# Attention: the query taps of half units 3 to 7 move from DVE to POOL, one half per head group

## The chip, the cores and the metric

One core of a Trainium2 chip runs the whole program. Its engines each have an instruction queue of their own and meet at semaphores: PE (TensorE, matmuls), DVE (VectorE), ACT (ScalarE), POOL (GpSimd) and SP, which only issues transfers. PSUM holds what PE writes; POOL can't reach it. The metric is the device time of one execution in microseconds.

## The reference, cut to what matters

A layer of attention with a kernel over its scores, then two rounds of a mixture of experts on the same tokens. Only the attention part is touched:

```python
attn = einsum('bhqd,bhkd->bhqk', q, k) * scale          # B=2, H=16, T=1024, hd=16
kernels = softmax(kp.reshape(B, H, 9)).reshape(B * H, 1, 3, 3)
attn0 = where(mask, 0.0, attn)                          # causal
attn = conv(attn0, kernels, padding 1, one 3x3 kernel per head)
p = softmax(where(mask, -inf, attn)); out = p @ v
```

A 3x3 convolution of the scores is a sum over nine taps. The kernel applies three of them (rows i = 0, 1, 2 of the 3x3 kernel, for each column j) to the queries: for each j, the query at t is the sum over i of the tap k[i][j] times the query at t + i - 1. Three such tapped queries are matched with three shifted copies of the keys.

## The kernel before

**Units and halves.** Heads lie in four units of eight heads (u = 0 to 3; 8 x 16 = 128 partitions), and a unit's 1024 queries in two halves of 512. Half n belongs to unit n // 2. A half's tapped queries (`qf`, 128 x 3 x 512, with helpers `q1a`, `q2a`, `q2b`) are made by `taps`, nine instructions on DVE: three `tensor_scalar` products, then six `scalar_tensor_tensor` (product and sum in one). Then ACT rounds them to fp32r in `round_q(n)` (`qhi`), DVE subtracts in `low_parts(n)` (`qlo`), and SP writes both to DRAM (`write_high`, `write_low`; for even n `write_low` also writes the unit's two key parts). The buffers exist once, so taps of a half wait until the low parts of the half before are done. POOL's `prepare(n)` multiplies tapped queries with keys for the masked corner terms, `round_keys(u)` splits the keys, and `own_terms(g)` does four small instructions that the output needs.

**Groups and slots.** The main loop has eight groups (g = 0 to 7) of four heads; a unit has two. Each group has NI = 12 slots: four for the first 512 queries (keys 0 to 3, widths 512, 384, 256, 128), four for the diagonal of the second 512 (the same widths), four full ones. In a slot PE makes scores for two pairs of heads (`scores`, two fp32r matmuls and a mask each) into `spair`, ACT takes exponentials (`exps`), and PE multiplies with the values one slot later (`weigh`). PE can't start a pair's scores before ACT has done that pair's exponentials of the slot before. Between them PE runs "ring" items into three PSUM banks, which DVE empties: score matmuls for the row maxima of the next group (`max`; the lower half from slot 2, the upper from slot 5), transposes (`turn`, `out`), and for odd g the corner sums (`diag`, slots 3 and 9). Every engine's queue is in order, so a wait of PE for a ring item's operand holds the scores behind it.

**Order around the change.** In group g DVE does the taps of half g + 2 in slots 0 to 2 (3 to 5 for g = 0), three instructions a slot between its ring items, and `low_parts` five slots after their start. ACT rounds in slot 3 (6 for g = 0). On SP's queue stand, at the end of a group's round, `write_low(n)`, `write_ao(g, 0)` (after slot 8) and `load_q2(g + 1, 1)`, which waits until all scores of group g are made; then, in the next round, `load_kq1(g + 2)`, which loads keys and high query parts head by head (first needed in slot 2), and `load_q1_high(g + 2)` (needed in slot 5). For odd g `write_high` stands ahead of `load_q1_high`. Half n is loaded two groups after it is made.

Of the kernel before, what the change touches and what calls it, by code (L numbers as in the profile page):

```python
# [23 lines left out]
ALU = mybir.AluOpType  # L24
# [18 lines left out]
NU = 2 * B  # L43
GH = 4
NG = NU * UH // GH
QB = 512
# [49 lines left out]
NI = len(ITEMS)  # L96
# [3 lines left out]
FIRST_HIGH = 12  # L100
FIRST_LEFT = (7, 7, 6)
TAP_AT = 3


def halves_of(g):
    return g + 2 if g + 2 < 2 * NU else None


def later(g):
    return 0 if g else 1  # L110
# [554 lines left out]
def block2(nc, sem, ident, qT, kT, vaug, vaug_t, kerP, consts, khi, klo, K, qs_d, ks_d, vrow_d, ao_d):  # L665
# [3 lines left out]
    with ExitStack() as ctx:  # L669
# [56 lines left out]
        def ucol(t, u, t0, shift):  # L726

            return t[:, u, LPAD + t0 + shift:LPAD + t0 + shift + QB]
# [48 lines left out]
        def _(sp):  # L777
# [84 lines left out]
            load_kq1(1)  # L862
            load_q1_high(1)
            for g in range(NG):
                n = halves_of(g)
                if 1 <= g < NG - 1:
                    load_kq1(g + 1)
                    if g % 2 and n is not None:
                        write_high(n)
                    load_q1_high(g + 1)  # L870
                    if g % 2 == 0 and n is not None:
                        write_high(n)
                if g >= 1:
                    write_ao(g - 1, 1)
                if g + 1 < NG:
                    load_q2(g + 1, 0)
                    load_vprev(g + 1)
                if g == 0:
                    write_high(n)
                if n is not None:  # L880
                    write_low(n)
                write_ao(g, 0)
                if g + 1 < NG:
                    load_q2(g + 1, 1)
            write_ao(NG - 1, 1)
# [3 lines left out]
        @block.gpsimd  # L889
        def _(pool):  # L890
            s = Steps(pool, pool_steps)
            def round_keys(u):

                if u > 1:
                    pool.wait_ge(k_out, 32 * (u - 1))
                nc.gpsimd.tensor_copy(khi[:], kT[:, u, :]).then_inc(khilo_ready, 1)
                pool.wait_ge(khilo_ready, 2 * u - 1)
                nc.gpsimd.tensor_tensor(klo[:], kT[:, u, :], khi[:].bitcast(F32),
                                        ALU.subtract).then_inc(khilo_ready, 1)

            def prepare(n):

                u, half = divmod(n, 2)
                if u:
                    pool.wait_ge(ring_full, ring_index[("diag", u - 1, half)] + 1)
                t0 = half * QB
                pool.wait_ge(taps_done, max(n + 1, 2))
                q_, a1, a2, b2 = tap_buffers(n)
                for kind, terms in enumerate((((q_[:, 0, :], -1), (a1, 0), (a2, 1)),
                                              ((q_[:, 0, :], -2), (q_[:, 1, :], -1), (b2, 0)))):  # L910
                    dp = dprod[:, kind, t0:t0 + QB]
                    s.mark(nc.gpsimd.tensor_tensor(dp, terms[0][0], ucol(kT, u, t0, terms[0][1]), ALU.mult))
                    s.link(nc.gpsimd.tensor_tensor(pa[:], terms[1][0], ucol(kT, u, t0, terms[1][1]), ALU.mult))
                    s.link(nc.gpsimd.tensor_tensor(dp, dp, pa[:], ALU.add))
                    s.link(nc.gpsimd.tensor_tensor(pa[:], terms[2][0], ucol(kT, u, t0, terms[2][1]), ALU.mult))
                    nc.gpsimd.tensor_tensor(dp, dp, pa[:], ALU.add).then_inc(dprod_ready, 1)
                    pool.wait_ge(dprod_ready, 2 * n + kind + 1)

            def own_terms(g):

                b, h0, w = g // 4, GH * (g % 4), g % 2
                pool.wait_ge(e01_ready, g + 1)
                if g >= 2:
                    pool.wait_ge(ao_ready, 2 * (g - 1))
                e = [e01[:, w, k, :, :].unsqueeze(3).to_broadcast([P, TB, GH, HD]) for k in range(2)]
                nc.gpsimd.tensor_tensor(esum[:, w], e01[:, w, 0], e01[:, w, 1], ALU.add).then_inc(own_ready, 1)  # L926
                s.mark(nc.gpsimd.tensor_tensor(own[:, w], vaug_t[:, b * TB:(b + 1) * TB, h0:h0 + GH, 0:HD], e[0],
                                               ALU.mult))
                pool.wait_ge(vprev_in, 16 * (g + 1))
                nc.gpsimd.tensor_tensor(vprev[:], vprev[:], e[1], ALU.mult).then_inc(own_ready, 1)  # L930
                pool.wait_ge(own_ready, 3 * g + 2)
                pool.wait_ge(pool_steps, s.n)
                nc.gpsimd.tensor_tensor(own[:, w], own[:, w], vprev[:], ALU.add).then_inc(own_ready, 1)

            prepare(0)
            prepare(1)
            for g in range(NG):
                n = halves_of(g)
                if n is not None and n % 2 == 0:
                    round_keys(n // 2)  # L940
                own_terms(g)
                if n is not None:
                    prepare(n)

        @block.scalar
        def _(act):
# [41 lines left out]
            for g in range(NG):  # L988
                for i in range(NI):
                    for pair in range(2):  # L990
                        exps(g, i, pair)
                    if i == 0 and g >= 1:
                        turn_out(g - 1, 1)
                    if i == QB // P:
                        turn_out(g, 0)
                    if i == turn_high_at(g):
                        place_max(g, 1)
                        own_exps(g)
                    if i == low_at(g) + 4 and g + 1 < NG:
                        place_max(g + 1, 0)  # L1000
                    if i == TAP_AT * (1 + later(g)) and halves_of(g) is not None:
                        round_q(halves_of(g))
            turn_out(NG - 1, 1)

        @block.tensor
# [109 lines left out]
        def _(dve):  # L1115
# [119 lines left out]
            for it in stage_items(-1, 1)[1:]:  # L1235
                ring_give(it)
            for g in range(NG):
                n, at = halves_of(g), TAP_AT * later(g)
                for i in range(NI):
                    items = stage_items(g, i)  # L1240
                    if i == finish_high_at(g):
                        finish_max(g, 1)
                        own_scores(g)
                    if i == low_at(g) + 3 and g + 1 < NG:
                        finish_max(g + 1, 0)
                    steps = range(3 * (i - at), 3 * (i - at) + 3) if n is not None and 0 <= i - at < 3 else ()
                    for m in range(max(len(items), len(steps))):
                        for it in items[m:m + 1]:
                            ring_give(it)
                        for step in steps[m:m + 1]:  # L1250
                            taps(n, [step])
                    if n is not None and i == at + 5:
                        low_parts(n)
            for it in stage_items(NG, 0):
                ring_give(it)

# [1085 lines left out]
```

## Time and profile before

| | |
|---|---|
| median of 3 runs | 1102.61 us (1100.21 to 1104.45) |
| the profiled execution | 1096.23 us, span 1094.5 us |
| PE busy | 923.3 us, 84% |
| DVE busy | 643.6 us, 59% |
| ACT busy | 420.6 us, 38% |
| POOL busy | 380.9 us, 35% |
| mean granted clock of PE | 0.84 |

The span runs from the first to the last instruction. Busy time is the time in which an engine works on an instruction; PE's is modelled and a busy PE may run at either of its clocks. The granted clock is 1.00 at 2.4 GHz and 0.50 at 1.2 GHz; a value between is a mix of both within the stretch. A row of the view by stretch reads: from:to in us, length, then busy us (and number) of PE, PEld (weight loads), DVE, ACT and POOL, the granted clock, the DMA engines' busy share and their GB/s. In a timeline a row reads: start, duration, engine, line, operation, output<-inputs, number, and in brackets the idle time before it and what ended it. Attention's main loop lies between 164 and 620 us of the span.

### The profile page before, as it was taken

Reading aid. Unit: us, or ns where it says so; the run is one execution under the profiler, and the core shown is the slowest. Engines: PE = TensorE matmul, PEld = TensorE weight load, DVE = VectorE, ACT = ScalarE, POOL = GpSimd, SP = SyncE. Lnnn points to the kernel's source line nnn. Section 1 sums busy time; section 2 is a strip of 40 time slices with the busy share of each in tenths; the row PEclk is TensorE's granted clock in tenths of the full one; section 3 lists DMA queues with packets and bytes.
Section 4 is the critical chain, followed back from the end, with each engine's and each line's share of the span. In section 5 each row is a group of like instructions: output and inputs, shape, how many; then the busy total and the mean of one; then the engine's idle time right before and its main releaser. Section 6 shows DMA issues by size and latency. Waiting matters only on the chain. (4 is left out here: it accounts for less than half of the span.)

```text
span 1094.5 us, 17369 instructions
## 1 busy us (share of the span) xinstructions
PE 923.3 (84%) x5328; PEld 675.2 (62%) x5328; DVE 643.6 (59%) x1752; ACT 420.6 (38%) x739; POOL 380.9 (35%) x411
## 2 busy tenths in 40 slices
PE   4768449899999999999999643699999999999992
PEld 2456236455656565656565333588888888888892
DVE  6851555676668677766482068653646466465434
ACT  0423201233343334343445343255446446544441
POOL 6111290416041522323001100335465454647541
PEclk8777655587888879796999865699999999999997
DMA  7051242125162535444331293122134124414524
GB/s 269 28 164 39 78 153 70 59 103 174 57 204 86 150 102 145 145 117 136 99 96 35 81 341 135 34 88 97 55 121 140 59 68 141 141 54 142 173 68 135
DMA packets 89024, 125.39 MB, mean 115 GB/s; under 512 B 27619, under 2 KB 58086, under 8 KB 88806
## 3 DMA queue, kind: packets, MB, share of 16 engines
q1 hardware_dynamic: 79590, 99.97, 28.7%
q0 software_dynamic: 8832, 24.13, 6.4%
q8 instruction: 52, 0.85, 0.3%
q14 instruction: 38, 0.31, 0.1%
q10 hardware_dynamic: 512, 0.13, 0.1%
HBM read 82.62 MB, written 41.44 MB: 113 GB/s over the span
## 5 line engine op out<-in xcount | busy, mean ns | idle before, releaser
L962 ACT ACTIVATE Pt<-spair 128x1024 f32<-128x1024 f32 (+1 forms) x192 | 154.5, 811 | 283.6 <-PE spair L1070 213.8
L1032 PE MATMUL ring<-K,Q 96*128 96x256 f32 (+3 forms) x377 | 173.9, 487 | 26.0 <-DMA Q<-q_parts_scratch 18.1
L1169 DVE CUSTOM_DVE_ANT_0 ring<-ring,max_mask 128x512 f32<-128x512 f32 (+3 forms) x281 | 141.4, 527 | 57.3 <-PE ring L1032 55.3
L1065 PE MATMUL spair<-Q,K 97*128 97x512 f32 (+3 forms) x384 | 161.9, 422 | 5.8 <-issue 4.1
L1066 PE MATMUL spair<-Q,K 96*128 96x512 f32 (+3 forms) x384 | 150.2, 391 | 0.0
L1696 POOL DMA_INDIRECT y_tokens<-yo,y_row x92 | 97.4, 1059 | 119.5 <-ACT yo L1896 110.7
L1688 POOL DMA_INDIRECT xd<-x_tokens,x_row x92 | 100.8, 1096 | 108.3 <-DVE x_row L2163 81.4
L1032 PEld LDWEIGHTS ring<-K,Q 96*128 96x128 f32 x377 | 89.1, 245 | 73.5 <-DVE mx L1169 34.1
L2283 DVE TENSOR_TENSOR xTlo<-xb,xThi 128x256 fp32r<-128x256 f32 x92 | 39.0, 424 | 151.3 <-ACT xThi L1927 150.9
L926 POOL TENSOR_TENSOR esum<-e 128x32 f32<-128x32 f32 x8 | 2.0, 252 | 304.3 <-ACT e L975 187.4
L1065 PEld LDWEIGHTS spair<-Q,K 97*128 97x128 f32 x384 | 85.5, 223 | 36.1 <-issue 23.5
L1915 ACT ACTIVATE h<-hb 128x512 f32<-128x512 f32 x92 | 55.0, 598 | 106.1 <-PE hb L1800 106.1
L1085 PE MATMUL pv<-Pt,vaug 128*32 128x512 f32 (+3 forms) x768 | 94.2, 574 | 0.1
L1066 PEld LDWEIGHTS spair<-Q,K 96*128 96x128 f32 x384 | 85.5, 223 | 7.5
L1173 DVE TENSOR_REDUCE mx<-ring 128x1 f32<-128x512 f32 x96 | 66.1, 689 | 32.9 <-PE ring L1032 32.5
L1800 PE MATMUL hb<-w1hi,xThi 128*128 x184 | 61.6, 416 | 18.9 <-DVE xTlo L2283 15.9
L1070 PE MATMUL spair<-mask_k,identb 128*128 128x130 bf16 (+2 forms) x288 | 72.5, 252 | 0.0
L1822 PE MATMUL yb<-w2hi,hThi 128*128 x368 | 67.6, 306 | 1.6 <-ACT yo L1896 0.9
L2278 DVE TENSOR_TENSOR hTlo<-tb,hThi 128x512 fp32r<-128x512 f32 x92 | 63.6, 691 | 8.4 <-ACT hThi L1921 3.8
L1896 ACT COPY yo<-yb 128x256 f32<-128x256 f32 x92 | 34.4, 374 | 80.7 <-PE yb L1822 80.7
L1070 PEld LDWEIGHTS spair<-mask_k,identb 128*128 128x128 bf16 x288 | 31.7, 110 | 50.7 <-issue 47.5
L1800 PE MATMUL hb<-w1lo,xThi 128*128 x184 | 59.4, 405 | 0.0
(333 smaller groups left out, 1701.4 us busy)
## 6 DMA issues: line engine op xcount, KB each, us to landing
Q<-q_parts_scratch SPq DMA_DIRECT2D x256, 96.0 KB, 2.2
K<-k_parts_scratch SPq DMA_DIRECT2D x64, 192.0 KB, 3.5
yg<-y_tokens SPq DMA_DIRECT2D x32, 256.0 KB
q_parts_scratch<-qhi SPq DMA_DIRECT2D x8, 768.0 KB, 3.7
q_parts_scratch<-qlo SPq DMA_DIRECT2D x8, 768.0 KB, 3.7
w1lo<-in_w1T SPq DMA_DIRECT2D x8, 512.0 KB, 10.1
w2lo<-in_w2T SPq DMA_DIRECT2D x8, 512.0 KB, 9.7
x_tokens<-xn SPq DMA_DIRECT2D x4, 1024.0 KB, 4.4
```

Of the source, the lines that this page charges most:

```text
L962: nc.scalar.activation(Pt[:, n % 2, 2 * pair:2 * pair + 2, off:QB], spair[pair][:, :, off:QB], ACT.Exp).then_inc(p_ready, 1)
L1032: last = nc.tensor.matmul(bank[:, 0:hi - lo], Q1[0:MROW, slot, qt * P:(qt + 1) * P], K[0:MROW, slot, lo:hi], start=True, stop=True)
L1065: nc.tensor.matmul(bank[:, o:QB], K[:, slot, keys], Q1[:, slot, q0:q1], start=True, stop=False)
L1066: last = nc.tensor.matmul(bank[:, o:QB], K[0:MROW, slot, keys], Q2[:, qb, h, o:QB], start=False, stop=not masked)
L1070: last = nc.tensor.matmul(bank[:, a:b_], identb[:], mask_k[:, ma - kt * P:mb - kt * P], start=False, stop=True)
L1085: last = nc.tensor.matmul(pv[32 * h:32 * h + 32, off:QB], vaug[:, c0:c0 + 32], Pt[:, n % 2, h, off:QB], start=(kt == FIRST_KT[qb]), stop=( ...
L1169: nc.vector.tensor_tensor_reduce(bank[:, 0:width], bank[:, 0:width], max_mask[:, QB - diag:QB - diag + width], 1.0, -BIG, ALU.add, ALU.max ...
L1173: nc.vector.tensor_reduce(mx[:, h, col:col + 1], bank[:, 0:width], X, ALU.max).then_inc(ring_free, 1)
L1688: pool.indirect_dma_start(xd[:, n % XB, :], None, xs_d[ph % B], at, bounds_check=T - 1).then_inc(xd_in[n % XB], 16)
L1696: pool.indirect_dma_start(ys_d[ph % B], at, yo[:, n % SL, :], None, bounds_check=2 * T + NTILE * P - 1).then_inc(y_out[n % SL], 16)
L1800: last = nc.tensor.matmul(hb[n % 2][:], xT[a][:, n % 2, c * P:(c + 1) * P], w1[b_][:, c, bass.ds(at, F)], start=(m == 0), stop=(m == 3 * D ...
L1822: last = nc.tensor.matmul(yb[:], hT[a][:, n % 2, f * P:(f + 1) * P], w2[b_][:, f, bass.ds(at, D)], start=(m == 0), stop=(m == 3 * FC - 1))
```

## The change

DVE keeps the taps of halves 0, 1 and 2. Those of halves 3 to 7 are computed by POOL, which does each product-and-sum as two instructions through the buffer `pa`: nine products and six sums a half, linked by semaphore waits from the second row on. `half_of(g)` takes the place of `halves_of(g)`: group 0 has half 2 (DVE) and, at its end on POOL, half 3; groups 1 to 4 have halves 4 to 7; groups 5 to 7 none. So a half is made up to one group earlier than before, and loaded as before.

ACT's `round_q(3)` stands in slot 0 of group 1, later ones in slot 9 (`ROUND_AT`). `low_parts(3)` stands in slot 1 of group 1, later ones at the end of a group's last slot. On SP's queue `write_high` and `write_low` of a half move behind `write_ao(g, 0)`, directly ahead of `load_q2(g + 1, 1)`; half 3 is written in group 1, its high part ahead of `load_q1_high(2)`. On POOL `round_keys` moves behind `own_terms`.

```diff
-def halves_of(g):
-    return g + 2 if g + 2 < 2 * NU else None
+ROUND_AT = 9
+def half_of(g):
+    return g + 3 if 1 <= g and g + 3 < 2 * NU else None
...
@@ SP
             for g in range(NG):
-                n = halves_of(g)
                 if 1 <= g < NG - 1:
                     load_kq1(g + 1)
-                    if g % 2 and n is not None:
-                        write_high(n)
+                    if g == 1:
+                        write_high(3)
                     load_q1_high(g + 1)
-                    if g % 2 == 0 and n is not None:
-                        write_high(n)
+                if g == 1:
+                    write_low(3)
                 if g >= 1:
                     write_ao(g - 1, 1)
                 if g + 1 < NG:
                     load_q2(g + 1, 0)
                     load_vprev(g + 1)
                 if g == 0:
-                    write_high(n)
-                if n is not None:
-                    write_low(n)
+                    write_high(2)
+                    write_low(2)
                 write_ao(g, 0)
+                if half_of(g) is not None:
+                    write_high(half_of(g))
+                    write_low(half_of(g))
                 if g + 1 < NG:
                     load_q2(g + 1, 1)
@@ POOL
+            def taps(n):
+                u, half = divmod(n, 2)
+                t0 = half * QB
+                pool.wait_ge(qhi_ready, n)
+                pool.wait_ge(qlo_ready, n)
+                q = [ucol(qT, u, t0, i - 1) for i in range(3)]
+                k = [[kerP[:, u, 3 * i + j:3 * i + j + 1] for j in range(3)] for i in range(3)]
+                q_, a1, a2, b2 = tap_buffers(n)
+                mid = {0: (q_[:, 0, :], q_[:, 0, :]), 1: (a1, a1), 2: (a2, b2)}
+                for j in range(3):
+                    s.mark(nc.gpsimd.tensor_scalar(mid[j][0], q[2], k[2][j], None, ALU.mult))
+                for i, j in ((i, j) for i in (1, 0) for j in range(3)):
+                    src, dst = (mid[j][0], mid[j][1]) if i == 1 else (mid[j][1], q_[:, j, :])
+                    s.link(nc.gpsimd.tensor_scalar(pa[:], q[i], k[i][j], None, ALU.mult))
+                    s.link(nc.gpsimd.tensor_tensor(dst, src, pa[:], ALU.add))
+                pool.wait_ge(pool_steps, s.n)
+                pool.sem_inc(taps_done, 1)
...
             for g in range(NG):
-                n = halves_of(g)
-                if n is not None and n % 2 == 0:
-                    round_keys(n // 2)
                 own_terms(g)
+                if g == 0:
+                    round_keys(1)
+                    prepare(2)
+                    taps(3)
+                    prepare(3)
+                n = half_of(g)
                 if n is not None:
+                    if n % 2 == 0:
+                        round_keys(n // 2)
+                    taps(n)
                     prepare(n)
@@ ACT
-                    if i == TAP_AT * (1 + later(g)) and halves_of(g) is not None:
-                        round_q(halves_of(g))
+                    if g == 0 and i == 2 * TAP_AT:
+                        round_q(2)
+                    if g == 1 and i == 0:
+                        round_q(3)
+                    if i == ROUND_AT and half_of(g) is not None:
+                        round_q(half_of(g))
@@ DVE
-                    steps = range(3 * (i - at), 3 * (i - at) + 3) if n is not None and 0 <= i - at < 3 else ()
+                    steps = range(3 * (i - TAP_AT), 3 * (i - TAP_AT) + 3) if g == 0 and 0 <= i - TAP_AT < 3 else ()
...
-                            taps(n, [step])
-                    if n is not None and i == at + 5:
-                        low_parts(n)
+                            taps(2, [step])
+                    if g == 0 and i == TAP_AT + 5:
+                        low_parts(2)
+                    if g == 1 and i == 1:
+                        low_parts(3)
+                    if i == NI - 1 and half_of(g) is not None:
+                        low_parts(half_of(g))
```

## Rows read from the trace of the kernel before

**Rows 1.** The page's totals: busy us (share of the span) xinstructions.
```profile
PE 923.3 (84%) x5328; PEld 675.2 (62%) x5328; DVE 643.6 (59%) x1752; ACT 420.6 (38%) x739; POOL 380.9 (35%) x411
```

**Rows 2.** The chain that ended last, 600 to 640: start us, us, what.
```profile
622.50 4.66 DMA xn<-attn_scratch
```

**Rows 3.** The view by stretch, groups 2, 3, 4 and 6 of the main loop.
```profile
306.20:359.30 53.10, 50.95 (x290) 30.59 (x286) 39.15 (x115) 21.63 (x28) 16.86 (x14) 0.87 0.48 149
359.30:420.30 61.00, 59.11 (x322) 36.93 (x318) 42.06 (x119) 21.74 (x28) 20.18 (x16) 0.80 0.38 113
420.30:475.00 54.70, 52.17 (x290) 31.23 (x286) 39.98 (x116) 21.63 (x28) 16.63 (x14) 0.84 0.47 145
...
535.90:580.90 45.00, 44.55 (x290) 27.16 (x286) 30.82 (x106) 20.36 (x27) 3.71 (x4) 1.00 0.42 118
```

**Rows 4.** The same view, the first 16 us of groups 1 and 6, and groups 1 to 6 summed.
```profile
244.60:260.60 16.00, 14.19 (x100) 9.09 (x92) 12.23 (x38) 5.67 (x9) 5.81 (x6) 0.99 0.64 186
...
535.90:551.90 16.00, 15.56 (x105) 9.53 (x101) 8.13 (x35) 7.08 (x11) 3.71 (x4) 1.00 0.78 222
sum 96.00, PE 85.78 PEld 54.76 DVE 63.89 ACT 38.52 POOL 35.61; mean PE 14.30 PEld 9.13 DVE 10.65 ACT 6.42 POOL 5.93
```

**Rows 5.** Waits of PE, 306.2 to 491 us: total us, times, longest us.
```profile
PE ring L1032 <- DMA Q<-q_parts_scratch: 2.0, 4, 0.7
```

**Rows 6.** Timeline of SP's queue around group 2's start and in its slot 6.
```profile
304.15 4.18 SPq L831 DMA_DIRECT2D Q<-q_parts_scratch  x8
308.49 1.22 SPq L148 DMA_DIRECT2D K<-k_parts_scratch  x2
...
336.11 0.55 SPq L788 DMA_DIRECT2D q_parts_scratch<-qlo  x1
...
337.36 1.00 SPq L792 DMA_DIRECT2D k_parts_scratch<-klo  x1
```

**Rows 7.** Groups by line and form, DVE, 150 to 640: busy us, mean ns.
```profile
L1139 DVE SCALAR_TENSOR_TENSOR qf<-qT,kerP,qf 128x512 f32<-128x512 f32 x12 | 9.4, 786 | 0.0
```

**Rows 8.** The same view, POOL, whole span: busy us, mean ns, idle before.
```profile
L914 POOL TENSOR_TENSOR dprod<-dprod,pa 128x512 f32<-128x512 f32 x16 | 20.4, 1273 | 1.3
...
L1709 POOL TENSOR_SCALAR xn<-z,sd 128x256 f32<-128x256 f32 x3 | 3.7, 1221 | 19.9 <-DVE sd L1980 19.9
...
L896 POOL CAST khi<-kT 128x1028 fp32r<-128x1028 f32 x3 | 3.1, 1041 | 0.2
...
L1711 POOL TENSOR_TENSOR xn<-xn,vkeep 128x256 f32<-128x256 f32 x3 | 2.2, 740 | 0.2
```

**Rows 9.** Timeline of DVE: low parts of half 2; group 2's start.
```profile
231.11 1.75 DVE L1149 TENSOR_TENSOR qlo<-qf,qhi 128x1536 fp32r<-128x1536 f32 x1
...
305.11 0.14 DVE L1169 DVE_READ_ACCUMULATOR2_ANT mx<- 128x1 f32 x1
...
312.35 0.28 DVE L1178 COPY mrow<-ring 16x128 f32<-16x128 f32 x1 [4.54 <-PE ring L1037]
```

**Rows 10.** Timeline of ACT: group 1's slots 1, 3 and 9, slot 9 of group 2.
```profile
249.41 1.70 ACT L962 ACTIVATE Pt<-spair 128x768 f32<-128x768 f32 x2
...
261.07 1.46 ACT L953 CAST qhi<-qf 128x1536 fp32r<-128x1536 f32 x1
...
293.79 1.02 ACT L962 ACTIVATE Pt<-spair 128x1024 f32<-128x1024 f32 x1 [1.32 <-PE spair L1066]
...
348.98 1.02 ACT L962 ACTIVATE Pt<-spair 128x1024 f32<-128x1024 f32 x1 [0.32 <-PE spair L1066]
```

**Rows 11.** Timeline of POOL: own terms, then prepare and keys, of groups 1, 2.
```profile
254.71 0.25 POOL L926 TENSOR_TENSOR esum<-e 128x32 f32<-128x32 f32 x1 [32.40 <-ACT e L975]
...
259.33 1.27 POOL L912 TENSOR_TENSOR dprod<-qf,kT 128x512 f32<-128x512 f32 x1
...
273.34 2.40 POOL L898 TENSOR_TENSOR klo<-kT,khi 128x1028 fp32r<-128x1028 f32 x1
...
315.60 0.25 POOL L926 TENSOR_TENSOR esum<-e 128x32 f32<-128x32 f32 x1 [39.85 <-ACT e L975]
```

More of the change, by code:

```diff
@@ L1237, in _ @@
             for g in range(NG):
-                n, at = halves_of(g), TAP_AT * later(g)
                 for i in range(NI):
```

## The prediction, made before the change was run

> **What bounds the kernel now.** I read four things in this order: the page's totals, the chain that ended last, the stage cut into head groups, and what TensorE waits for at a group's start. PE is busy 84% of the span, DVE 59%, POOL 35% [rows 1]. The chain begins at 622.50 with the loading of what attention wrote [rows 2]: the second block starts when attention ends and knows nothing of how it got there, so a microsecond won or lost in attention is one in the whole. Attention's main loop has eight groups (g = 0 to 7), cut here where a group's first score matmuls start. Groups 2 to 5 take 53.1, 61.0, 54.7 and 60.9 us (group 5 repeats group 3 and has no row here), with PE busy 96% and the granted clock at 0.80 to 0.87, a mix of 2.4 and 1.2 GHz. Group 6, the first without taps, has the same numbers of matmuls as groups 2 and 4 (290) and takes 45.0 us at a clock of 1.00 [rows 3]. So PE is the bound, and its clock is half of the matter.
>
> What precedes the fall is in the first 16 us of a group. Over groups 1 to 6 PE is busy 85.78 of 96 us; group 1 idles 1.81, group 6 idles 0.44, so groups 2 to 5 idle 10.22 - 1.81 - 0.44 = 7.97 us together [rows 4]. In them PE's waits for a DMA of the next group's queries and keys are four, one a group, and sum to 2.0 us [rows 5]; the rest I put down to DVE, which has taps to do there. These transfers have no slack: each is waited for already, although SP issues it as soon as its queue lets it [rows 5, 6].
>
> **What is removed.** In groups 1 to 5 DVE loses nine tap instructions at the group's start, the six that multiply and add of 0.79 us and three shorter ones [rows 7]: at most 7.1 us a group. DVE is no bound over a group (39.15 of 53.1 us in group 2 [rows 3]), so this is worth only PE's idle time in slots 2 and 3. I count all of it as gone: 1.81 us in group 1, and 7.97 less 2.0 in groups 2 to 5. Group 0 keeps its taps.
>
> **What is added on POOL, half 3.** A half costs nine products (tensor_scalar) and six sums (tensor_tensor). A sum is 1.27 us plus 0.08 of idle time for a linked wait (1.3 us over 16 [rows 8]), so 1.35. A product of 512 columns isn't in the trace. The same operation on 256 columns takes 1.22, so it is between 1.22 (all fixed) and 2.44 (all by column). tensor_tensor goes from 0.74 to 1.27 between these widths, x1.72 [rows 8], which makes 2.1 us; I take that, the nearest behaviour seen. With the link: 9 x 2.18 + 6 x 1.35 = 27.7 us (19.8 and 30.8 at the bounds).
>
> Taps of half 3 wait until the low parts of half 2 are done, 231.11 + 1.75 = 232.9 [rows 9], since they overwrite the same buffer. They end at 232.9 + 27.7 = 260.6. ACT now has round_q(3) in slot 0 of group 1, ahead of the exponentials of slot 1, which started at 249.41 [rows 10]. The rounding takes 1.46 more [rows 10], so they start at 262.1: 12.7 us late, and behind them PE's scores of slot 2, which wait for p_ready, DVE, and all the ring. Less the 1.81 us of idle time gone: +10.9.
>
> **Half 4.** POOL goes on with prepare(3), own_terms(1), round_keys(2), taps(4). In the trace own_terms take 254.71 to 259.33 (4.6), prepare and the keys 259.33 to 275.74 (16.4) [rows 11], of which the keys are 1.04 + 2.40, 3.5 with the wait [rows 8, 11]. So taps(4) end at 260.6 + 4.6 + 16.4 + 27.7 = 309.3. ACT has done its exponentials of slot 9 at 294.8 [rows 10] + 10.9 = 305.7, so round_q(4) waits 3.6 us. Group 1: +14.5.
>
> **Halves 5 to 7** are covered as long as the groups stay long. own_terms start 9.4 us into group 2 (315.6 - 306.2 [rows 11]), so taps end 9.4 + 4.6 + 27.7 = 41.7 us into groups 2 and 4, and 45.2 into group 3, which has the keys. Slot 9 of group 2 ended at 350.0, 43.8 us in [rows 10]. Cost nothing; without this cover it is a rival.
>
> **SP's queue.** This is the edit that costs most. Up to now the order at a group's end is load_q2(g+1, 1), load_kq1(g+2). Now write_low(n) stands ahead of both, and it waits for low_parts, which DVE does last in slot 11. At the end of group 1 DVE finishes its last maximum at 305.25 [rows 9]; low_parts (1.75) makes 307.0. write_low issues in 0.6 us and, for even n, the two key writes take until 338.36 - 336.11 = 2.25 us from its start. So load_q2, which started at 304.15, starts at 309.1 for even n (+4.9) and 307.6 for odd (+3.4), and the loads that PE waits for in slot 2 come as much later, since they follow it without a pause at 308.49 [rows 6]. PE executes in order: scores behind the waiting ring matmul wait too. The delay falls into groups 2 and 4 (n = 4, 6) and 3 and 5 (n = 5, 7): 2 x 4.9 + 2 x 3.4 = 16.6, on the 2.0 waited already: 18.6 us of idle time where 7.97 were: +10.6. From below: were the queue's delay fully hidden, this term would be -6.0 (only DVE's idle time gone), which no row supports; from above there is the clock (rival A). The query and key writes (1.8 MB) also precede the loads on the same queue; I price that at nothing beyond the issue, since the transfers of load_q2 overlap them.
>
> low_parts itself lies in DVE's idle time: after finishing the taps of slot 0 DVE waits 4.54 us for PE [rows 9]. round_keys(1) moves behind own_terms(0), where POOL idles until 209.6: nothing. high writes ahead of load_q1_high no longer block it in odd groups: these come earlier, worth nothing as no wait on them is seen. Clock: I leave the half-clock stretches as they are, since idle time at the same place of the group remains and is larger.
>
> **Sum.** 14.5 + 10.6 = +25.1 us. The profiled execution took 1096.2 us (span 1094.5), so 1121.3 on its scale; it was 6.4 below the median of the runs shown, 1102.6. Against the median: 1127.7, so 1128. With the product at 1.22: half 3 ends at 252.7, +3.0, half 4 is hidden, sum +13.6. At 2.44: +14.0, then 6.7 in slot 9, sum +31.3.
>
> **A rule that speaks against the change.** In the first 16 us of groups 1 to 5 PE idles 1.6 to 2.5 us and then the clock falls; group 6 idles 0.44 and it doesn't fall [rows 3, 4]. The Trainium skill, "TensorE: Matmul & The Clock Gate", section "HAM oscillation — how this bites in real kernels", says that a DMA wait in each round of a loop makes each round begin at the low clock. By that rule the wait in slot 2 keeps the clock low in every group and the gain of group 6 is not to be had; the trace agrees. By the rule the time is at least my sum's, and at most rival A's.
>
> On the product's price the Trainium skill, "GPSIMD Engine Reference", section "4.1 Engine selection", says that an operation with one input runs at roughly line rate on GpSimd. The trace doesn't agree for this operation: 1.22 us for 256 columns, while a cast of 1028 columns took 1.04 [rows 8]. By the rule it would be rival B.
>
> **Rivals.**
> A, the clock falls earlier. A stall of 12.7 us in group 1 and of 4 to 5.5 in groups 2 to 5 comes right before slots 2 and 3, which run at full clock now. In each group up to 16 - 6.2 (where slot 2 begins) - 2 = 8 us of work could run at 1.2 GHz; what is bound by columns doubles, short matmuls less. At half of it, 5 x 4 = +20: 1148. For: the same group's rows [rows 4]. [...] Chance 0.17.
> B, cheap products. At the rate of POOL's cast (1.04 us for 1028 columns, 0.52 for 512) taps take 9 x 0.60 + 8.1 = 13.5 and end at 246.4, no wait of ACT; sum -1.8 + 10.6 = +8.8: 1111. Chance 0.12.
> C, faster. If SP's delay is hidden and the idle time in slots 2 and 3 goes, the clock stays up and groups 2 to 5 go the way of group 6: 45.0, and 52 for the odd ones, which took some 7 more. POOL then binds, as slot 9 can't be passed before 41.7 (45.2) us and 9.3 follow it (359.3 - 350.0): 51.0, 54.5, 51.0, 52.0 instead of 53.1, 61.0, 54.7, 60.9 = -21.2; with +14.5 in group 1, -7: 1096. With the product at 1.22 the groups are 45.0, 52, 45.0, 52: -35.7 + 3.0 = -33: 1070. It decides when PE's idle time at a group's start drops to group 6's. For: group 6. Against: PE already waits for these very transfers [rows 5]. Chance 0.15.
> D, no net change: product cheap and half of the queue's delay hidden, 1102 to 1108. Chance 0.08.
>
> **Numbers.** The forecast has 0.48, with its own range 1116 to 1134 from the product's bounds. The range for all runs from 1100, which takes in B and D and leaves out most of C, to 1148 with A. A measurement tells 0.5% (5.5 us) from no change. Faster 0.14, within 0.5% 0.09, slower 0.77.
>
> **What would show it.** POOL's product rows on 128x512 near 2.1 us; an ACT gap of some 12 us before round_q in slot 0 of group 1 and a PE gap beside it; SP's load_q2 for the second half starting 3.4 or 4.9 us after the last exponentials of a group may begin; PE waits "<-DMA Q" of 4 to 5.5 us in slot 2 of groups 2 to 5; the clock still near 0.8 to 0.87 there. It is wrong if the product is near 0.5 us, if PE's wait in slot 2 stays under 1 us, or if the clock of groups 2 to 5 rises to 1.00.

## The result, and the profile after

| | before | changed |
|---|---|---|
| median of the runs timed together, us | 1102.93 (1100.21 to 1104.45, 4 runs) | 1120.97 (1115.99 to 1127.82, 4 runs) |
| ratio to before, 95% interval | | 1.0207, 1.0151 to 1.0262 |
| profiled execution, us | 1096.2 | 1127.8 |
| its span, us | 1094.5 | 1126.1 |

The changed kernel is 2% slower, and the interval is clear of no change. The profiled execution of the changed kernel is the slowest of its four and that of before is faster than its median, so the two traces lie 31.6 us apart and the medians 18.0; the traces show where time goes, the ratios how much. Medians here and below are of all executions, while each ratio leaves out those that took over 1.5% longer than the fastest of their kernel.

The totals of the page of the changed kernel, to be held against [rows 1]:

```profile
PE 925.6 (82%) x5328; PEld 679.7 (60%) x5328; DVE 621.3 (55%) x1707; ACT 421.5 (37%) x739; POOL 485.5 (43%) x486
```

PE's busy time hardly moves. DVE is 22.3 us lighter, POOL 104.6 us heavier. The chain that ended last now leaves attention at 650.21 instead of 622.50 [rows 2], so 27.7 of the 31.6 us are in attention:

```profile
650.21 5.18 DMA xn<-attn_scratch
```

The view by stretch, groups 1 to 6 of the changed kernel (us, PE, PEld, DVE, ACT and POOL busy, granted clock, DMA share, GB/s), against [rows 3]:

```profile
244.59:312.85 68.26, 61.06 (x322) 37.80 (x318) 38.74 (x112) 23.20 (x29) 64.07 (x48) 0.75 0.34 107
312.85:367.37 54.52, 46.70 (x290) 28.31 (x286) 33.67 (x107) 21.94 (x28) 37.45 (x29) 0.94 0.47 146
367.37:432.47 65.10, 59.95 (x322) 37.60 (x318) 34.63 (x110) 21.95 (x28) 40.80 (x31) 0.79 0.35 106
432.47:495.93 63.46, 53.73 (x290) 32.54 (x286) 35.06 (x107) 21.96 (x28) 37.31 (x29) 0.81 0.44 125
495.93:562.50 66.57, 62.39 (x322) 39.66 (x318) 33.68 (x114) 20.59 (x27) 3.54 (x4) 0.74 0.32 95
562.50:608.63 46.13, 44.50 (x290) 27.11 (x286) 31.60 (x106) 20.35 (x27) 3.56 (x4) 1.00 0.40 115
```

Group 1 took 61.6 us before (306.2 - 244.6, the starts in [rows 3, 4]) and takes 68.3: +6.7. Groups 2 to 5 took 229.7 and take 249.7: +20.0. Group 6 is 1.1 longer. In groups 3 to 5 PE waits more and also spends more time busy (before 59.11 and 52.17 in groups 3 and 4 [rows 3], now 59.95 and 53.73) with the clock down from 0.80 and 0.84 to 0.79 and 0.81. Group 2 is the exception: PE waits there too, but its clock rose from 0.87 to 0.94, and the group is only 1.4 us longer.

**Group 1.** Timelines of POOL and ACT (start us, us, what, in brackets the idle time before and who ended it): the first and last instructions of the taps of half 3, and ACT beside them.

```profile
232.29 1.58 POOL L932 TENSOR_SCALAR qf<-qT,kerP 128x512 f32<-128x512 f32 x1 [10.78 <-DVE qlo L1180]
...
252.05 1.56 POOL L935 TENSOR_SCALAR pa<-qT,kerP 128x512 f32<-128x512 f32 x1
253.69 1.26 POOL L936 TENSOR_TENSOR qf<-q2b,pa 128x512 f32<-128x512 f32 x1
```
```profile
255.06 1.47 ACT L980 CAST qhi<-qf 128x1536 fp32r<-128x1536 f32 x1 [6.30 <-POOLq L938]
...
256.44 0.81 ACT L989 ACTIVATE Pt<-spair 128x768 f32<-128x768 f32 x1
...
300.97 1.02 ACT L989 ACTIVATE Pt<-spair 128x1024 f32<-128x1024 f32 x1 [1.32 <-PE spair L1097]
301.89 1.47 ACT L980 CAST qhi<-qf 128x1536 fp32r<-128x1536 f32 x1
```

The taps take 232.29 to 254.95, 22.7 us. Slot 1's exponentials start at 256.44, 7.0 later than the 249.41 of [rows 10]. The rounding in slot 9 (301.89) has no idle time before it: here there is no second stall, as the taps of half 4 are done at 299.13. PE's waits in group 1 show the first one (us in total, times, longest):

```profile
PE spair L1096 <- ACT Pt L989: 6.6, 1, 6.6
```

**SP's queue.** Timeline of SP's queue at the starts of groups 2 and 3 (312.85 and 367.37), to be held against [rows 6]; the last fence is before at the start of its group 3 (359.30):

```profile
313.75 0.52 SPq L789 DMA_DIRECT2D q_parts_scratch<-qlo  x1
314.32 0.62 SPq L792 DMA_DIRECT2D k_parts_scratch<-khi  x1
314.98 1.00 SPq L793 DMA_DIRECT2D k_parts_scratch<-klo  x1
316.07 5.28 SPq L832 DMA_DIRECT2D Q<-q_parts_scratch  x8
...
368.09 0.55 SPq L789 DMA_DIRECT2D q_parts_scratch<-qlo  x1
368.73 4.43 SPq L832 DMA_DIRECT2D Q<-q_parts_scratch  x8
```
```profile
357.34 3.58 SPq L831 DMA_DIRECT2D Q<-q_parts_scratch  x8
```

Before, `load_q2` (L831 there) began 2.05 us ahead of group 2 (304.15 against 306.20) and 1.96 ahead of group 3. Now it begins 3.22 behind group 2 and 1.36 behind group 3: 5.3 and 3.3 later. The low write is what it stands behind: low_parts in slot 11 ends at 313.7 (DVE's timeline of the changed kernel):

```profile
311.76 1.97 DVE L1180 TENSOR_TENSOR qlo<-qf,qhi 128x1536 fp32r<-128x1536 f32 x1
```

PE's waits from 306 to 570, where [rows 5] had 2.0 us in four:

```profile
PE ring L1063 <- DMA Q<-q_parts_scratch: 24.0, 4, 8.1
```

They are 6.8, 4.8, 8.1 and 4.2 us in groups 2 to 5.

**After the wait.** Group 2 cut by hand, the changed kernel:

```profile
316.85:320.85 4.00, 2.45 (x18) 1.03 (x17) 0.28 (x1) 1.70 (x3) 0.00 (x0) 1.00 1.03 355
320.85:324.50 3.65, 0.00 (x0) 0.00 (x0) 0.00 (x0) 0.26 (x1) 2.27 (x3) 0.96 0.77 230
324.50:331.50 7.00, 5.36 (x26) 3.43 (x27) 2.34 (x9) 1.20 (x2) 6.95 (x5) 0.53 0.85 246
331.50:367.00 35.50, 34.53 (x227) 21.53 (x226) 28.71 (x89) 16.43 (x20) 28.23 (x22) 1.00 0.30 90
```

The clock falls right behind PE's idle time, and here it is back after 7 us. In group 3 it isn't: 0.59 from 380 to 400 and 0.82 to 417, with PE busy for 36.7 of these 37 us.

### The profile page after: what moved, and what is told of

The parts are those of the page before. It is cut to its first block and busy times, and to the rows that moved or that the text cites. A ratio compares the mean times of both kernels' runs of the same rounds, so it can differ in the third digit from the quotient of the medians.

```text
span 1126.1 us, 17403 instructions
## 1 busy us (share of the span) xinstructions
PE 925.6 (82%) x5328; PEld 679.7 (60%) x5328; DVE 621.3 (55%) x1707; ACT 421.5 (37%) x739; POOL 485.5 (43%) x486
## 5 line engine op out<-in xcount | busy, mean ns | idle before, releaser
L1856 PE MATMUL yb<-w2lo,hThi 128*128 x368 | 59.8, 286 | 0.0
```

Of the source, the lines that this page charges most:

```text
L1856: last = nc.tensor.matmul(yb[:], hT[a][:, n % 2, f * P:(f + 1) * P], w2[b_][:, f, bass.ds(at, D)], start=(m == 0), stop=(m == 3 * FC - 1))
```

## The experiments

All ratios are to the kernel before, timed beside each, with a 95% interval. The first five, in the order in which they are told:

| what | median, us | ratio (interval) |
|---|---|---|
| 1. low write behind the next loads | 1080.54 (6 runs) | 0.981 (0.976 to 0.986) |
| 2. half 3 rounded in slot 3 | 1123.75 (6) | 1.023 (1.018 to 1.028) |
| 3. both | 1083.05 (6) | 0.981 (0.976 to 0.987) |
| 4. before, low parts in the last slot | 1148.11 (6) | 1.040 (1.034 to 1.046) |
| 5. before, most tap work left out | 1089.12 (12) | 0.989 (0.985 to 0.993) |

**1. The low write behind the loads.** The changed kernel; only the place of `write_low` in SP's queue is other, for halves 4 to 7 (for even halves the two key writes move with it).

```diff
                     load_q1_high(g + 1)
-                if g == 1:
-                    write_low(3)
+                    if g + 2 < 2 * NU:
+                        write_low(g + 2)
...
                     write_high(half_of(g))
-                    write_low(half_of(g))
```

> The changed kernel with write_low of a half moved on SP's queue from ahead of load_q2(g+1, 1) to behind load_kq1 and load_q1_high of the next round; all else as changed. Theory Q (the queue): PE's waits for query transfers in groups 2 to 5, 6.8 + 4.8 + 8.1 + 4.2 = 23.9 us in the profile after, fall to the 2 us that the kernel before had, so about 21 us less than the changed kernel: 1100. Rival P (POOL's work beside DVE is what costs, through contention and a longer POOL chain): the waits go but other idle time takes their place, 1115 or more.

Measured: 1080.54 us, 40 below the changed kernel's median and 22 below before. The view by stretch of groups 1 to 5, and PE's waits from 300 to 560:

```profile
240.59:308.83 68.24, 64.10 (x322) 40.78 (x318) 39.50 (x112) 23.21 (x29) 61.18 (x46) 0.72 0.37 110
308.83:356.37 47.54, 44.59 (x290) 27.07 (x286) 33.44 (x107) 21.93 (x28) 36.33 (x29) 1.00 0.57 167
356.37:407.98 51.61, 49.90 (x322) 31.16 (x318) 36.42 (x110) 21.72 (x28) 42.67 (x32) 0.97 0.46 134
407.98:455.70 47.72, 44.56 (x290) 27.06 (x286) 35.75 (x107) 21.74 (x28) 38.72 (x30) 1.00 0.58 167
455.70:513.11 57.41, 56.84 (x322) 35.59 (x318) 35.63 (x114) 20.38 (x27) 6.25 (x5) 0.82 0.37 106
```
```profile
PE ring L1062 <- DMA Q<-q_parts_scratch: 4.8, 7, 2.0
```

Groups 2 to 5 take 204.3 us instead of the changed kernel's 249.7. Of these 45.4 us PE's DMA waits are 19.2 (24.0 - 4.8). The other 26 are mostly PE's busy time, 222.8 against 195.9, at a clock of 1.00, 0.97, 1.00 and 0.82 in groups 2 to 5 instead of 0.94, 0.79, 0.81 and 0.74. So the place of one write per group costs 45 us in the profiles and 40 in the medians, and more of it through the clock than through waiting. The write itself, its bytes and the work of low_parts are all still there.

**2 and 3. Half 3 rounded in slot 3.** Against the stall in slot 0 of group 1: first in the changed kernel, then on top of experiment 1.

```diff
-                    if g == 1 and i == 0:
+                    if g == 1 and i == 3:
                         round_q(3)
...
-                    if g == 1 and i == 1:
+                    if g == 1 and i == 5:
                         low_parts(3)
```

> The changed kernel with round_q(3) moved from slot 0 to slot 3 of group 1 and low_parts(3) from slot 1 to slot 5; all else as changed. Theory S (the stall of ACT behind POOL's taps): ACT's wait of 6.3 us and the rounding of 1.5 us leave the path, PE idles about 6 us less in slot 1 and 2 of group 1: 1115. Rival: the group was held by POOL's chain later on (taps of half 4 before slot 9), so the time comes back there: 1121.

> Both edits, the writes behind the loads and round_q(3) in slot 3. If queue and stall are separate and add up: 1121 - 21 - 6 = 1094, which is 0.8% under the kernel before, the worth of DVE's relief at the groups' starts (some 8 us of PE idle time). If the relief also keeps PE's clock up as in group 6, groups 2 to 5 take 45 to 52 us each and the time is 1070. If relief is worth nothing: 1103.

Measured: 1.023 against the changed kernel's 1.021, and 0.981 against the 0.981 of experiment 1: no difference that can be told, either time. PE's waits of experiment 2 in group 1, ACT's rounding in slot 9 and POOL's first tap of half 4 show why:

```profile
PE spair L1096 <- ACT Pt L989: 5.2, 2, 4.7
```
```profile
300.63 1.47 ACT L980 CAST qhi<-qf 128x1536 fp32r<-128x1536 f32 x1 [7.74 <-POOLq L938]
```
```profile
277.81 1.56 POOL L932 TENSOR_SCALAR qf<-qT,kerP 128x512 f32<-128x512 f32 x1 [1.79 <-DVE qlo L1180]
```

The stall has moved, not gone. The rounding of half 3, at 259.15, has no idle time before it any more. But PE and ACT now reach slot 9 before POOL is through with half 4, whose taps had also waited 1.8 us for the later `low_parts(3)`: they end at 300.52, against 299.13 in the changed kernel. ACT waits 7.7 us for them and PE 4.7 us for ACT (6.2 and 3.1 in experiment 3), and group 1 takes 66.8 instead of 68.3. This is the rival of the expectation, and the wait in slot 9 that the prediction had for half 4. With half 3 on POOL its chain bounds group 1, and moving one consumer only changes where that is felt.

**4. The kernel before with late low parts.** DVE keeps the taps, halves keep their groups; only low_parts goes to slot 11, and with it the low write.

```diff
-                    if n is not None and i == at + 5:
+                    if n is not None and i == (NI - 1 if g else at + 5):
                         low_parts(n)
```

> The kernel before with one thing of the change alone: low_parts of halves 3 to 7 in the last slot instead of slot 5; taps stay on DVE. write_low then holds SP's queue ahead of load_q2 at the end of groups 1 to 5. Theory Q: PE waits 4 to 8 us for a query transfer in slot 2 of groups 2 to 6, about 28 us in all, of which some 8 us of idle time behind DVE's taps are hidden; 1120 to 1125, so the whole loss of the change without POOL's work. Rival P (POOL's work costs): under 1108.

Measured: 1148.11, +43 us. Late low parts, without a single POOL tap, are twice as dear as the whole change. PE's waits from 306 to 600 in its profile, and SP's queue at the start of its group 2 (298.08):

```profile
PE ring L1032 <- DMA Q<-q_parts_scratch: 38.5, 7, 8.4
```
```profile
298.78 0.55 SPq L788 DMA_DIRECT2D q_parts_scratch<-qlo  x1
299.37 0.62 SPq L851 DMA_DIRECT2D attn_scratch<-ao  x1
302.55 4.04 SPq L831 DMA_DIRECT2D Q<-q_parts_scratch  x8
```

Groups 2 to 6 wait 7.0 to 9.0 us each and run at 0.74 to 0.78, group 6 among them (62.0 us, 45.0 before [rows 3]). It went beyond what I expected for two reasons: the waits are 38.5 us where I had 28, and PE's busy time in groups 2 to 6 is 291.0 us where before has 265.7, which I had not counted.

This run does not price the queue's order by itself. It is not so that every half is loaded two groups after it is made: in the kernel before an odd half belongs to the unit of the very next group, so at the end of groups 1, 3 and 5 `load_q2` reads the low part that has just been written, and waits for the write to land (the 2.6 us without an issue ahead of 302.55). At the starts of groups 2, 4 and 6 the load is therefore late by need, whatever its place. Only at the starts of groups 3 and 5 is it the order alone; PE waits 8.5 and 9.0 us there. In the changed kernel every half from 4 on is made a group earlier and this need is gone, so experiment 1 is the test of the order.

**5. The kernel before with most tap work left out.** Of the nine tap instructions of a half, seven are not executed for halves 3 to 7 (the queries of these halves lack seven of their nine products). What remains is the order of before without DVE's load.

```diff
                         for step in steps[m:m + 1]:
-                            taps(n, [step])
+                            if n < 3 or step in (0, 8):
+                                taps(n, [step])
```

> The kernel before with seven of the nine tap instructions of halves 3 to 7 left out on DVE (the first and the last stay; the output is not the reference's); nothing is added to POOL, no order is changed. It prices DVE's relief alone. If relief is worth only PE's idle time in slots 2 and 3: 8 us less, 1095. If the clock stays up in groups 1 to 5 as it does in group 6: 1065 to 1075. If PE's idle time there is no consequence of the taps: 1103.

Measured: -1.1%, while experiment 1, whose DVE is relieved too, gains 1.9% (the intervals overlap by 0.1%). PE's waits from 240 to 560:

```profile
PE ring L1032 <- DMA Q<-q_parts_scratch: 14.7, 9, 4.8
```

In before the same view gives 2.8 us. Once DVE is quick, PE in odd groups waits for the upper queries (4.7 us in group 1, 4.8 in group 3, 1.4 in group 5). `load_q1_high` stands behind `write_high` of the half made in that very group and needs it. So relief of DVE uncovers a transfer, which the change itself moves out of the way, as it makes each half a group earlier.

The other five:

| what | median, us | ratio (interval) |
|---|---|---|
| 6. changed, low parts in slot 10 | 1112.14 (6) | 0.983 (0.974 to 0.991), see text |
| 7. no. 1, half 3 on DVE | 1074.03 (6) | 0.976 (0.971 to 0.981) |
| 8. no. 1, POOL's taps left out | 1072.45 (6) | 0.972 (0.967 to 0.978) |
| 9. no. 7, all taps on DVE | 1093.71 (12) | 0.992 (0.988 to 0.996) |
| 10. no. 9, taps in slots 5 to 7 | 1081.22 (6) | 0.984 (0.978 to 0.991) |

**6. Low parts in slot 10** of the changed kernel.

```diff
-                    if i == NI - 1 and half_of(g) is not None:
+                    if i == NI - 2 and half_of(g) is not None:
                         low_parts(half_of(g))
```

> The changed kernel with low_parts of halves 4 to 7 one slot earlier (slot 10 instead of 11); SP's order as changed. The same bytes and the same number of issues stand ahead of the loads, but DVE is done before load_q2 could start. If the wait for low_parts in the queue is what costs: PE's waits for queries fall to those of the kernel with the writes behind the loads, 1080 to 1090. If the transfer itself or its issue ahead of the loads costs: 1110 or more.

Inconclusive. The six executions fall into two kinds, 1081 and 1084 against 1109 to 1122; the ratio is that of the first two, and the profile is of the second kind. There the DMA waits are 3.4, 1.3, 2.9 and 0 us in groups 2 to 5, 7.6 in all, but the four groups take 236.0 us, where the changed kernel has 249.7 and experiment 1 204.3, with PE busy 226.2 of them at clocks of 0.77 to 0.82. The write still leaves just ahead of the load:

```profile
312.73 0.52 SPq L789 DMA_DIRECT2D q_parts_scratch<-qlo  x1
...
315.06 5.67 SPq L832 DMA_DIRECT2D Q<-q_parts_scratch  x8
```

So what the expectation wanted, `low_parts` done before `load_q2` could start, was not reached. The two quick executions have a mean clock of 0.859 and 0.863, the four others 0.821 to 0.835; what decides between them was not shown, as the only trace is of the other kind.

**7. Half 3 on DVE**, on top of experiment 1: DVE makes its taps in slots 9 to 11 of group 0, POOL only those of halves 4 to 7.

```diff
                 if g == 0:
                     round_keys(1)
                     prepare(2)
-                    taps(3)
                     prepare(3)
...
-                    steps = range(3 * (i - TAP_AT), 3 * (i - TAP_AT) + 3) if g == 0 and 0 <= i - TAP_AT < 3 else ()
+                    at, n = (TAP_AT, 2) if i < 9 else (9, 3)
+                    steps = range(3 * (i - at), 3 * (i - at) + 3) if g == 0 and 0 <= i - at < 3 else ()
...
-                            taps(2, [step])
+                            taps(n, [step])
```

> The kernel with the writes behind the loads, and the taps of half 3 on DVE again, in slots 9 to 11 of group 0 (POOL keeps halves 4 to 7). If POOL's long taps of half 3 are what holds ACT in slot 0 of group 1 (PE waited 3.5 us for an exponential there): group 1 falls from 68 to about 60 us and the time to 1072. If DVE's taps in group 0 cost as much as they save, or the clock of group 1 falls anyway: 1080.

Measured: 1074.03, the fastest version that computes everything, 2.4% below before. Its group 1:

```profile
245.02:298.34 53.32, 51.33 (x322) 32.16 (x318) 39.40 (x113) 23.07 (x29) 50.88 (x39) 0.94 0.47 141
298.34:343.90 45.56, 44.49 (x290) 27.14 (x286) 35.90 (x107) 21.71 (x28) 38.91 (x30) 1.00 0.57 174
343.90:402.82 58.92, 58.54 (x322) 36.55 (x318) 37.88 (x110) 21.73 (x28) 45.69 (x34) 0.80 0.40 117
```

Group 1 takes 53.3 us, not 68.2, at a clock of 0.94, not 0.72. Yet the whole gains only 6.5 us over experiment 1 (and 8.6 against before, which had a median of 1104.8 beside this one and of 1102.7 beside that), since in its profile group 3 is at 0.80 (58.9 us against 51.6) and group 4 takes 51.9 against 47.7. The intervals of the two experiments overlap, so the gain itself is not sure. Which odd group falls to the low clock differs from one profile to the next; with one profile of each kernel, whether the kernel or the single execution decides it is open.

**8. POOL's taps left out**, on top of experiment 1: of 15 instructions of a half one is executed, so the queries of halves 3 to 7 are incomplete.

```diff
-                for j in range(3):
+                for j in range(1):
                     s.mark(nc.gpsimd.tensor_scalar(mid[j][0], q[2], k[2][j], None, ALU.mult))
-                for i, j in ((i, j) for i in (1, 0) for j in range(3)):
+                for i, j in ():
```

> The kernel with the writes behind the loads and with 14 of the 15 tap instructions left out on POOL (one product stays; the output is not the reference's). It prices POOL's added work, 5 halves of 22.7 us. If that work is hidden but for the stall in group 1: 1072 to 1076. If POOL's work slows DVE and through it PE all along: 1060 or less. If it costs nothing: 1080.

Measured: 1072.45, 8 us below experiment 1 (the intervals overlap by 0.2%) and level with experiment 7. POOL's added work therefore costs about what the stall in group 1 costs, and nothing beyond it that can be told.

**9 and 10. Is POOL needed at all?** Experiment 7 with the taps of halves 4 to 7 on DVE as well, each half still made a group earlier: first in the slots of before (at a group's start), then in slots 5 to 7 (`at` is 5).

```diff
                     if n % 2 == 0:
                         round_keys(n // 2)
-                    taps(n)
                     prepare(n)
...
-                    at, n = (TAP_AT, 2) if i < 9 else (9, 3)
-                    steps = range(3 * (i - at), 3 * (i - at) + 3) if g == 0 and 0 <= i - at < 3 else ()
+                    at, n = ((TAP_AT, 2) if i < 9 else (9, 3)) if g == 0 else ((0 if g > 1 else TAP_AT), half_of(g))
+                    steps = range(3 * (i - at), 3 * (i - at) + 3) if n is not None and 0 <= i - at < 3 else ()
```

> The version with half 3 on DVE and the low write behind the loads, and now the taps of halves 4 to 7 on DVE as well, in the slots where the kernel before has them (3 to 5 of group 1, 0 to 2 later); each half is still made a group earlier than in before, rounded in slot 9, its low parts in slot 11. POOL makes no taps. Theory 'DVE's relief': the taps at a group's start cost what leaving them out of the kernel before gave back, 1.1% or 12 us, so 1074 + 12 = 1086. Theory 'earlier half': all of the gain comes from the upper queries that no longer wait for a write of the same group, so POOL isn't needed: 1074, with PE waits of some 2 us in slots 2 and 3 as before but no fall of the clock in even groups.

> The same, with DVE's taps of halves 4 to 7 in slots 5 to 7 of their group, away from its start. If it is the place of the taps and not the engine that matters (DVE idles for PE later in a group), 1074 to 1078 and group 2 and 4 at a clock near 1.00; if DVE's time as such matters, like the run with taps in the first slots, 1086.

Measured: 0.992 and 0.984, where POOL's taps had 0.976. With DVE's taps at the start, the gain is less than half; the first interval doesn't overlap that of experiment 7. Moved to slots 5 to 7 they are in between, and this interval overlaps both neighbours; its groups 2 and 4 have clocks of 1.00 and 0.93. Group 2 of experiment 9, then of experiment 10:

```profile
307.70:362.56 54.86, 52.16 (x290) 31.29 (x286) 40.07 (x116) 21.85 (x28) 16.64 (x14) 0.84 0.47 145
```
```profile
301.15:350.31 49.16, 45.67 (x290) 26.99 (x286) 37.97 (x116) 21.72 (x28) 15.78 (x14) 1.00 0.55 162
```

In the first 16 us of group 2 PE is busy 13.30 us in experiment 9 and 14.31 in experiment 10; it waits for DVE 1.2 and 0.4 us of them, for transfers 1.5 and 1.3. DVE's taps ahead of the maxima held PE up. That the lower clock came from this is argued, not shown (see the last section).

**The account** in per cent of before. Half earlier and low write behind the loads, all taps on DVE: -0.8 (no. 9). Halves 4 to 7 on POOL: -1.6 more (no. 7). Half 3 on POOL too: +0.5 (no. 1; its interval overlaps that of no. 7). Low write ahead of the loads: +4.0 (the changed kernel). Sum +2.1.

## Why the prediction came out right, and where it was wrong

The time was forecast at 1128 and came at 1121, by the mechanism that was named as the dearest. But two of its terms were far too small, with opposite signs, and one too large, so that the time came out so near is in good part luck.

- **PE and its clock bound the kernel.** Right, and more so than I used it.
- **DVE's relief and the earlier half: -1.8 and -6.0.** Mis-sized. I counted only PE's idle time. Experiment 1's groups 2 to 5 take 204.3 us where before took 229.7: -25.4. Groups 2 and 4 go at a clock of 1.00, as rival C described (47.5 and 47.7 us, where it had 45.0 if POOL doesn't bind), and groups 3 and 5 take 51.6 and 57.4 where it had 52.
- **The earlier high writes, "worth nothing as no wait on them is seen"**, of the upper queries in odd groups. Wrong. No wait was seen because DVE was later. Experiment 5 shows 4.7 and 4.8 us there as soon as DVE is quick.
- **POOL's product, 2.1 us.** Too dear: 1.57 (30 of them, mean 1569 ns), inside the bounds. Taps took 22.7, not 27.7. The sum's 1.27 was right. The Trainium skill, "GPSIMD Engine Reference", section "4.1 Engine selection", has one-input operations at roughly line rate; at the rate of the cast that would be 0.52, and the trace doesn't agree.
- **Stall in group 1, +14.5.** Place and chain right, size not: exponentials of slot 1 were 7.0 late, not 12.7, and the wait in slot 9, 3.6, was absent, though it came, 7.7 long, once experiment 2 had taken the first one away. Group 1 is 6.7 longer. What removing the stall returns is 6.5 us (no. 7 against no. 1) or 8 (no. 8), although no. 7 has group 1 14.9 us shorter than no. 1: group 3 gives part back.
- **Halves 5 to 7, low_parts, round_keys hidden.** Right for the taps: in the changed kernel ACT's roundings in slot 9 of groups 2 to 4 have no idle time before them, and experiment 8 finds no cost beyond group 1's stall. The other two were not tested by themselves.
- **SP's queue, load_q2 4.9 and 3.4 late.** Right, 5.3 and 3.3 (the terms given, 307.0 + 2.25 against 304.15, make 5.1 and not 4.9). The waits became 24.0 us instead of 18.6. `load_q2` also took 5.28 us to issue in group 2 where I used 4.18, but experiment 1 has 5.18 there with no low write ahead, so that isn't the write's doing.
- **"I leave the half-clock stretches as they are."** This is the step that failed most. The queue's term was +16.6 of delay; experiment 1 puts it at 40 us by the medians and 45 by the profiles, more than half of it busy time at a lower clock. Rival A said so, but it added the clock to a base which, without the late write, runs far better than before does. In groups 2 to 5 of the profiles the gain was 19.4 us larger than forecast (25.4 against 6.0) and the queue's cost 28.8 larger (45.4 against 16.6): +9.4 together, against 7.8 too much in group 1, and 1.1 in group 6. So errors of 19 and 29 us left a sum of +27.8 in groups 1 to 6, where +25.1 was forecast.

The rule on the clock that I weighed (the Trainium skill, "TensorE: Matmul & The Clock Gate", "HAM oscillation — how this bites in real kernels": a DMA wait in each round makes each round begin cold) did show: in group 2 the wait for queries and keys is followed by a clock of 0.53. The measurement differs in two things. What follows isn't alike from round to round: 7 us in group 2, over 20 in group 3. And a small wait need not bring it: in group 2 of experiment 1 PE waits 2.0 us for the same transfer and the clock stays at 1.00.

## What to carry to other kernels

An in-order DMA queue is part of the schedule: before a producer is made later, look at what stands behind its write, and put a write that waits behind the loads that don't need it. A few microseconds of idle TensorE may cost as much again in clock, and removing them may return as much, so price both sides of a change at the clock that would then hold, not at that of the old profile. A transfer without waits in the old profile may be hidden only by the engine that you are about to relieve.

## What the runs showed of the hardware that was not expected

- **POOL's multiply by a per-partition scalar** took 1.57 us on 128x512 f32 and 1.22 on 128x256 [rows 8]: x1.28, while its two-input operation goes x1.72. Width alone doesn't give the ratio.
- **PE's idle time at a group's start doesn't decide its clock by itself.** The prediction's rival C took it for what decides. The first 16 us of group 2, before and in experiment 1:

```profile
306.20:322.20 16.00, 13.85 (x93) 8.43 (x89) 11.39 (x37) 7.41 (x11) 6.52 (x6) 0.98 0.80 226
```
```profile
308.83:324.83 16.00, 13.69 (x96) 8.47 (x93) 8.25 (x34) 6.24 (x10) 6.61 (x6) 1.00 0.78 209
```

PE idles 2.15 us before and 2.31 in experiment 1, yet the group runs at 0.87 before and at 1.00 there. So that relief of DVE keeps the clock up by taking away this idle time is not shown.

- **The clock can fall, and stay down, with hardly any idle time.** Group 3 of experiment 7 (the last row of its view) idles 0.38 us in 58.92 and has a clock of 0.80. In experiment 1's group 1 PE idles 3.51 of 11.41 us from 240.59 on; then it is busy all of 10 us at a clock of 0.50, and all of the next 23 at 0.62. Groups of odd number, which have 322 matmuls instead of 290, run low in most kernels here, even where even groups are at 1.00. What decides it was not found.
- **DVE beside POOL.** `low_parts` took 1.75 us before ([rows 9], and alike for the other five halves of the loop). In the changed kernel it took 2.60 and 1.97 for halves 3 and 4, with the same shape, where POOL's two-input operations of `prepare` run beside it. POOL's own instruction, else 1.28 us, is stretched too:

```profile
256.56 2.60 DVE L1180 TENSOR_TENSOR qlo<-qf,qhi 128x1536 fp32r<-128x1536 f32 x1 [5.52 <-ACT qhi L980]
```
```profile
257.62 2.67 POOL L916 TENSOR_TENSOR dprod<-dprod,pa 128x512 f32<-128x512 f32 x1
```

At the ends of groups 2 to 4 of the same kernel POOL is idle and `low_parts` takes 1.75 or 1.76 again; in experiment 8 it takes 1.74 or 1.75 for every half. The Trainium skill, "SBUF — State Buffer", section "Who interferes with whom", says that a DVE instruction with two SBUF inputs contends with POOL's reads; the trace agrees. As experiments 7 and 8 are level, four halves of taps on POOL cost the kernel nothing that can be told by this way either.
